# One core prepares byte offsets on ScalarE and lets SyncE fetch all 128 single table rows of a round

**Profile.** One profiled execution on the slowest core, in us unless ns is written; L12 is line 12 of the kernel. 1 busy time (PEld: TensorE's weight loads), 2 busy tenths in 40 slices (PEclk: granted clock), 3 DMA queues, 4 the chain that ended last, 5 costly groups with the idle time before them and its releaser, 6 DMA issues.

```text
span 4292.0 us, 57770 instructions
## 1 busy us (share of the span) xinstructions
PE 2160.5 (50%) x10204; PEld 1780.8 (41%) x10251; DVE 1223.2 (28%) x3115; ACT 439.7 (10%) x1390; POOL 1854.5 (43%) x1938
## 2 busy tenths in 40 slices
PE   8722223333334334544444445555556677787862
PEld 8622222222333223433333334344445566676741
DVE  9801111111212121222232223233333521111147
ACT  2000000000000000000000001010111121221203
POOL 0064444444444444544445444444444265555520
PEclk5566666666667667767777777777777899988976
DMA  5132222222222222222222222222222244444451
GB/s 204 63 95 60 59 59 65 66 65 64 71 71 64 70 60 62 73 66 71 71 67 74 63 62 72 69 67 74 68 71 69 66 132 136 143 141 135 144 177 60
DMA packets 211682, 361.84 MB, mean 84 GB/s; under 512 B 46696, under 2 KB 133558, under 8 KB 211534
## 3 DMA queue, kind: packets, MB, share of 16 engines
q0 software_dynamic: 92112, 226.49, 18.2%
q1 hardware_dynamic: 110266, 126.48, 9.3%
q10 hardware_dynamic: 9156, 7.48, 0.5%
HBM read 327.93 MB, written 57.52 MB: 90 GB/s over the span
## 4 chain that ended last, share of the span: by engine, by line
SPq 38%; issue 32%; PE 11%; another core or an unknown queue 8%; DVE 5%; DMA 3%; DVEq 2%; ACT 1%; ACTq 0%; PEld 0%; POOL 0%; PEldq 0%; POOLq 0%
SPq L420 25%; SPq L290 9%; SPq L417 4%; PE bank L1373 4%; PE bank L1379 4%; PE bank L1238 2%; DMA row_buf<-table 1%; DMA stage<-y 1%; DMA rng<-in_src_dram 1%; PE bank L1258 1%; ACT ring L737 1%; PE bank L1364 1%; DVE stage L839 0%; DVE acc L1156 0%
## 5 line engine op out<-in xcount | busy, mean ns | idle before, releaser
L516 POOL DMA_INDIRECT stage<-table,ring_idx x739 | 698.4, 945 | 1036.3 <-ACT ring_idx L638 732.6
L516 POOL DMA_INDIRECT ring<-table,ring_idx x792 | 748.8, 945 | 628.7 <-issue 228.4
L1258 PE MATMUL bank<-stage 128*128 128x257 f32 x1030 | 313.7, 470 | 741.8 <-ACT stage L702 590.0
L1258 PEld LDWEIGHTS bank<-stage 128*128 128x128 f32 x1030 | 245.0, 243 | 803.5 <-issue 689.1
L1258 PE MATMUL bank<-ring,hot 128*128 128x257 f32 x1056 | 298.2, 444 | 207.1 <-DVE hot L925 185.2
L1048 DVE TENSOR_TENSOR acc<-acc,bank 128x257 f32 x196 | 82.8, 423 | 987.5 <-remote 463.2
L1258 PEld LDWEIGHTS bank<-ring,hot 128*128 128x128 f32 x1056 | 235.3, 227 | 260.9 <-DVE hot L925 154.9
L1379 PE MATMUL bank<-stage,ring 128*128 128x256 f32 x976 | 256.3, 416 | 95.0 <-ACT ring L737 66.3
L551 POOL DMA_INDIRECT y<-ring,slots x192 | 197.1, 1026 | 228.5 <-DVE ring L1129 178.8
L1275 PE MATMUL bank<-ident,mS 128*128 128x128 f32 x98 | 30.6, 410 | 505.3 <-ACT mS L644 503.5
L1373 PE MATMUL bank<-ring,stage 128*128 128x128 f32 x1984 | 260.1, 290 | 38.0 <-issue 25.9
(11 more groups left out here) (231 smaller groups left out, 2924.2 us busy)
## 6 DMA issues: line engine op xcount, KB each, us to landing
stage<-in_L_gnn_w_dram SPq DMA_DIRECT2D x128, 512.0 KB
row_buf<-table SPq DMA_DIRECT2D x3072, 1.0 KB
stage<-table ACTq DMA_DIRECT2D x1024, 1.0 KB
ring<-table,ring_idx POOLq DMA_INDIRECT x792
y<-zeros SPq DMA_DIRECT2D x49, 256.0 KB, 2.1
stage<-y SPq DMA_DIRECT2D x14, 896.0 KB, 7.2
stage<-table,ring_idx POOLq DMA_INDIRECT x739
stage<-in_L_gnn_b_dram SPq DMA_DIRECT2D x64, 128.0 KB
```

Source lines behind the costliest of these rows:

```text
L516: pool.indirect_dma_start(out=ring(q)[:, j, 0:D], out_offset=None, in_=table[:, :], in_offset=bass.IndirectOffsetOnAxis(ap=ring_idx[:, q, ...
L1258: last = pe.matmul(bank[:, 0:D + 1], hots[:, j, :], ring(q)[:, j, :], start=j == 0, stop=j == n - 1)
```

**Timings so far.**

- time, median of 3 (lowest, highest): 4297.76 us (4293.56, 4300.29)
- the profiled execution: its time, its span: 4293.79 us, 4292.0 us
- busy PE / PE weight load / DVE / ACT / POOL: 2160.5 / 1780.8 / 1223.2 / 439.7 / 1854.5 us
- single rows issued by SP, by ACT: 3072, 1024, 1.0 KB each
- SP's first and last row issue: 211.0 us, 3316.9 us
- chain of waits, by engine: SPq 38%, issue 32%, PE 11%, unknown queue 8%, DVE 5%, DMA 3%
- chain of waits, by SP line: L420 (row DMA) 25%, L290 (row address) 9%, L417 (list into registers) 4%

**Computes.**

```python
ones = jnp.ones((src.shape[0],), feats.dtype)
deg_out = jnp.clip(jax.ops.segment_sum(ones, src, num_segments=n), 1.0)
deg_in = jnp.clip(jax.ops.segment_sum(ones, dst, num_segments=n), 1.0)
h = feats * jax.lax.rsqrt(deg_out)[:, None]
m = jax.ops.segment_sum(h[src], dst, num_segments=n) * jax.lax.rsqrt(deg_in)[:, None]
gc = m @ W_gc + b_gc
x = gc + (feats @ W_res + b_res)
core = _moe_ff(x, Wg, bg, w1, b1, w2, b2)
y = x + core
mean = jnp.mean(y, axis=0)
var = jnp.mean((y - mean) ** 2, axis=0)
return (y - mean) * jax.lax.rsqrt(var + BN_EPS) * gamma + beta
# around it: out = layernorm(x_in + the above)
```

**Modification.** SP now fetches all 128 rows into `row_buf`, and ScalarE issues none. The list of node numbers goes into one half-line instead of two; ScalarE multiplies it by 1,024 into `row_off` (two halves), and SP loads these byte offsets into registers, 32 at a time, and uses them as offsets into the table seen as bytes. ScalarE's copy into the ring is of 128 partitions instead of 96 and stands behind the second group of a step (the first round: the last) instead of the fourth, and it waits for the last addition of the round before. TensorE's wait for ScalarE's rows goes. The lists are fetched one round ahead, at the start of a round's fetch.

```diff
-        row_list = rng[0:1, :, 0:P].bitcast(I32)
+        row_list = rng[0:1, 0, 0:P].bitcast(I32)
+        row_off = sb("row_off", [1, 2, P], I32)
         row_buf = sb("row_buf", [P, 2, D])
+        row_bytes = row_buf[:, :, :].bitcast(U8)
+        table_bytes = table.rearrange("n d -> (n d)").bitcast(U8)
...
-        def row_of(eng, reg):
-
-            node = nc.s_assert_within(eng.snap(reg), 0, N - 1,
-                                      skip_runtime_bounds_check_because="the list of sources holds nodes")
-            return table[bass.ds(node, 1), :]
...
-            def fetch_rows(it, par):
-                sp.wait_ge(listed, it * 16 + 16)
+            def fetch_rows(it, par, final=False):
+                sp.wait_ge(offsets_ready, it + 1)
                 sp.sem_inc(sp_starts, 1)
-                for b in range(SP_ROWS // BLOCK):
-                    sp.load(row_regs, row_list[0:1, par, b * BLOCK:(b + 1) * BLOCK])
-                    for r in range(BLOCK):
-                        home = row_buf[b * BLOCK + r:b * BLOCK + r + 1, par, :]
-                        sp.dma_start(home, row_of(sp, row_regs[r])).then_inc(sp_rows[b], 16)
-                for b in range(SP_ROWS // BLOCK):
-                    sp.wait_ge(sp_rows[b], it * (16 * BLOCK) + 16 * BLOCK)
+                if not final:
+                    list_rows(it + 1)
+                for b in range(P // BLOCK):
+                    _, offsets = nc.values_load_multi_w_load_instructions(
+                        row_off[0:1, par, b * BLOCK:(b + 1) * BLOCK], engines=[mybir.EngineType.SP], min_val=0,
+                        max_val=(N - 1) * ROW_BYTES, skip_runtime_bounds_check_because="the list of sources holds nodes")
+                    for r, offset in enumerate(offsets):
+                        p = b * BLOCK + r
+                        sp.dma_start(row_bytes[p:p + 1, par, :], table_bytes[bass.ds(offset, ROW_BYTES)].rearrange("(o e) -> o e", o=1)
+                                     ).then_inc(sp_rows, 16)
+                sp.wait_ge(sp_rows, it * (16 * P) + 16 * P)
                 sp.sem_inc(rows_there, 1)
...
-                act.load(row_regs, row_list[0:1, bass.ds(par, 1), r0:r0 + ACT_ROWS])
-                for r in range(ACT_ROWS):
-                    act.dma_start(ring(ROW_Q)[r0 + r:r0 + r + 1, CPG - 1, 0:D], row_of(act, row_regs[r])).then_inc(act_rows, 16)
...
+            def offsets(r, par):
+                act.wait_ge(listed, r * 16 + 16)
+                act.sem_inc(act_starts, 1)
+                act.activation(row_off[0:1, par, :] if isinstance(par, int) else row_off[0:1, bass.ds(par, 1), :], row_list,
+                               ACT.Copy, scale=float(ROW_BYTES)).then_inc(offsets_ready, 1)
+
+            def place_rows(it, par, first):
+                if not first:
+                    act.wait_ge(acc_added, it * RING)
                 act.wait_ge(rows_there, it + 1)
                 act.sem_inc(act_starts, 1)
-                act.activation(ring(ROW_Q)[0:SP_ROWS, CPG - 1, 0:D], row_buf[0:SP_ROWS, bass.ds(par, 1), :],
-                               ACT.Copy).then_inc(rows_placed, 1)
+                act.activation(ring(ROW_Q)[:, CPG - 1, 0:D], row_buf[:, bass.ds(par, 1), :], ACT.Copy).then_inc(rows_placed, 1)
...
-                    if q < ACT_TURNS:
-                        fetch_rows(it, par, q, first)
-                    if q == ACT_TURNS - 1:
-                        place_rows(it, par)
+                    if first and q == 0:
+                        offsets(1, 1)
+                    if q == (ROW_Q - 1 if first else PLACE_Q):
+                        place_rows(it, par, first)
+                        if more:
+                            offsets(it + 2, par)
...
-                        pe.wait_ge(act_rows, it * (16 * (P - SP_ROWS)) + 16 * (P - SP_ROWS))
```

More of the change, by code:

```diff
@@ L8 @@
 U32 = mybir.dt.uint32
+U8 = mybir.dt.uint8
 I16 = mybir.dt.int16
@@ L39 @@
 BLOCK = 32
-SP_ROWS = 96
-ACT_ROWS = 8
-ACT_TURNS = (P - SP_ROWS) // ACT_ROWS
+ROW_BYTES = 4 * D
+PLACE_Q = 1
 MAIN = 3
@@ L231, in graph_moe_kernel @@
         code_ready = sem("code_ready")
-        listed, list_read, sp_starts = sem("listed"), sem("list_read"), sem("sp_starts")
-        sp_rows = [sem(f"sp_rows{b}") for b in range(SP_ROWS // BLOCK)]
-        rows_there, rows_placed, act_rows = sem("rows_there"), sem("rows_placed"), sem("act_rows")
+        listed, offsets_ready, sp_starts = sem("listed"), sem("offsets_ready"), sem("sp_starts")
+        sp_rows, rows_there, rows_placed = sem("sp_rows"), sem("rows_there"), sem("rows_placed")
         idx_ready = sem("idx_ready")
@@ L406, in weights, with list_rows @@
                 sp.dma_start(b2s[:, par, :], b2[bass.ds(e, 1), :].rearrange("o d -> (o d)").partition_broadcast(P)).then_inc(b2_in[par], 16)
-            row_regs = [sp.alloc_register(f"sp_row{r}") for r in range(BLOCK)]
-            def list_rows(it, par):
+            def list_rows(it):
                 at = it * (RING * CPG * P) + (ROW_Q * CPG + CPG - 1) * P
-                sp.dma_start(row_list[0:1, par, :], src[bass.ds(at, P)].rearrange("(o e) -> o e", o=1)).then_inc(listed, 16)
-            def fetch_rows(it, par):
-                sp.wait_ge(listed, it * 16 + 16)
+                sp.dma_start(row_list, src[bass.ds(at, P)].rearrange("(o e) -> o e", o=1)).then_inc(listed, 16)
+            def fetch_rows(it, par, final=False):
+                sp.wait_ge(offsets_ready, it + 1)
                 sp.sem_inc(sp_starts, 1)
-                for b in range(SP_ROWS // BLOCK):
-                    sp.load(row_regs, row_list[0:1, par, b * BLOCK:(b + 1) * BLOCK])
-                    for r in range(BLOCK):
-                        home = row_buf[b * BLOCK + r:b * BLOCK + r + 1, par, :]
-                        sp.dma_start(home, row_of(sp, row_regs[r])).then_inc(sp_rows[b], 16)
-                for b in range(SP_ROWS // BLOCK):
-                    sp.wait_ge(sp_rows[b], it * (16 * BLOCK) + 16 * BLOCK)
+                if not final:
[9 more added lines that the diff above has]
+                sp.wait_ge(sp_rows, it * (16 * P) + 16 * P)
                 sp.sem_inc(rows_there, 1)
@@ L426, in _ @@
             sp.wait_ge(nb_done, 1)
-            list_rows(0, 0)
+            list_rows(0)
             sp.wait_ge(table_first, 16)
@@ L430, in _ @@
             fetch_rows(0, 0)
-            list_rows(1, 1)
             fetch_rows(1, 1)
-            with sp.Fori(1, (STEPS - 1) // 2) as i:
+            with sp.Fori(1, (STEPS - 1) // 2 - 1) as i:
                 for par in range(2):
                     it = i * 2 + par
-                    sp.wait_ge(list_read, it - 1)
-                    list_rows(it, par)
                     sp.wait_ge(rows_placed, it - 1)
+                    sp.sem_inc(sp_starts, 1)
                     fetch_rows(it, par)
+            for par in range(2):
+                sp.wait_ge(rows_placed, STEPS - 4 + par)
+                fetch_rows(STEPS - 3 + par, par, par == 1)
             sp.wait_ge(slots_mm, 1)
@@ L679, in _, with step @@
             act.wait_ge(code_ready, 1)
[L681 to L692, removed]
-                act.load(row_regs, row_list[0:1, bass.ds(par, 1), r0:r0 + ACT_ROWS])
-                for r in range(ACT_ROWS):
-                    act.dma_start(ring(ROW_Q)[r0 + r:r0 + r + 1, CPG - 1, 0:D], row_of(act, row_regs[r])).then_inc(act_rows, 16)
-                if turn == ACT_TURNS - 1:
-                    act.sem_inc(list_read, 1)
-            def place_rows(it, par):
+            def offsets(r, par):
[6 more added lines that the diff above has]
+                    act.wait_ge(acc_added, it * RING)
                 act.wait_ge(rows_there, it + 1)
                 act.sem_inc(act_starts, 1)
-                act.activation(ring(ROW_Q)[0:SP_ROWS, CPG - 1, 0:D], row_buf[0:SP_ROWS, bass.ds(par, 1), :],
-                               ACT.Copy).then_inc(rows_placed, 1)
-            def step(it, first):
+                act.activation(ring(ROW_Q)[:, CPG - 1, 0:D], row_buf[:, bass.ds(par, 1), :], ACT.Copy).then_inc(rows_placed, 1)
+            def step(it, first, more=True):
                 par = 0 if first else nc.s_assert_within(act.snap(it & 1), 0, 1,
@@ L711, in step @@
                     group_ticks(it * RING + q)
-                    if q < ACT_TURNS:
-                        fetch_rows(it, par, q, first)
-                    if q == ACT_TURNS - 1:
-                        place_rows(it, par)
+                    if first and q == 0:
[4 more added lines that the diff above has]
+                            offsets(it + 2, par)
+            offsets(0, 0)
             step(0, True)
-            with act.Fori(1, STEPS - 1) as it:
+            with act.Fori(1, STEPS - 3) as it:
                 step(it, False)
+            with act.Fori(STEPS - 3, STEPS - 1) as it:
+                step(it, False, False)
             it = STEPS - 1
```

**Outcome.** The kernel now needs 1.8% more time.

The changed kernel takes 4380.59 us, median of 8 runs (4371.11 to 4389.31), against 4302.9 us before (8 runs); the ratio is 1.0178, with a 95% interval of 1.0158 to 1.0198. It is slower by 78 us, less than 2% but clear of the noise. The profiled execution took 4370.78 us, span 4369.0 us.

What follows compares the result with a forecast made beforehand. The prediction took SP's row issuing to bound the gather rounds: from 4302.9 us, 385 + 50 us less, less some 20 us for new waits on ScalarE's earlier copy, gives 3885 us, with a range of 3700 to 4290 us.

Steps and rivals of the forecast that it cites:

- What sets the pace: Gather rounds: SP sets the pace, 2.1 us a row while GpSimd issues indirect DMAs, 0.41 us otherwise; 96 us a round.
- One instruction per row: SP's rows: one instruction left, some 0.28 us fast and 0.7 us slow; a round takes about 80 us.
- With two instructions: SP's rows, a case towards the other side: two instructions per row, a round comes to 95 us and little changes.
- 16 us in each of 24 rounds: Gather rounds: about 80 us a round, 16 us less in some 24 rounds, 385 us of the sum.
- The new wait on ScalarE: ScalarE's earlier copy: new waits there take some 20 us off the saving.
- ScalarE freed of 32 issues: Last eight rounds, where ticks crowd and PE, DVE and ACT set the pace more than SP: 5 to 8 us less.

**Why the prediction was wrong.**

The forecast was 3885 us, faster by 10%; the change came out slower by 1.8%.

**What sets the pace: right, with one reading off.** The forecast had SP's row instructions set the length of a gather round, SP being slow while GpSimd issues indirect DMAs and quick otherwise, with 0.3 to 0.4 us from row to row. With half of the gathers left out, the changed kernel took 3717 us and a round 71.7 instead of 99.8 us, and SP's slow instructions, those followed by the next one only after 0.6 us or more, fell from 52 to 25 a round. But the forecast read a slow instruction as 0.7 us and 24 slow rows as 72 of them. In the kernel before, a round has 54 slow instructions, which take either 0.7 or 1.4 us to the next one's start, 1.03 us on average. (Its terms for that round, 24 rows of 2.1 us, 72 of 0.41 us and 14 us, add up to 94 us, not 96.)

**One instruction per row: wrong, and the largest missed term.** The forecast had both the address operation and the move go, which would give a round of 80 us. Only the address operation went: the trace has 4,096 moves beside 4,096 DMAs, and a slow move takes as long as a slow DMA, 1.10 against 1.09 us. With two instructions the forecast itself counted 95 us a round and little change, and that is what the rows alone brought: with ScalarE's copy put back behind the fourth group a round took 96.4 us and the kernel 4274 us, against 4303 before. By the forecast's own 16 us in each of 24 rounds this step is worth some 385 us, an estimate. With fixed addresses, where a row is the DMA alone, the kernel took 3817 us and a round 77.8 us; but there the loads of the offsets were gone as well, 7.9 us a round with the change. With them a round would be some 86 us, an estimate, so that one instruction per row gives 80 us isn't shown either.

**So where the saving went.** The byte offsets do pay: with SP at 96 rows, and the copy behind the fourth group, they brought the kernel to 4015 us (ratio 0.9363, 0.9314 to 0.9413). The other 32 rows, moved to SP as well, took it back to 4274 us. The two halves of the change nearly cancel: SP issues 256 row instructions in a round instead of 288 and one more 2 us load, and 52 to 54 of them are slow in either case. Moving all the rows to SP by node numbers, with the copy at its new place, took 4816 us, 513 us over the kernel before; taking off the 105 us of that place (below), an estimate, leaves some 400 us for the rows.

**The new wait on ScalarE: mis-sized, 20 us forecast, about 105 us measured, and this is the main cause of the slower time.** With the copy behind the second group instead of the fourth the kernel takes 4381 instead of 4274 us, and a ratio of 0.9934 to the kernel before becomes 1.0178. ScalarE's timeline with the change shows what stands behind the copy (in brackets the idle time before):

```profile
741.06 0.42 ACT L691 ACTIVATE stage<-row_buf 128x256 f32 x1 [75.18 <-SPq L421]
742.62 0.31 ACT L683 ACTIVATE row_off<-rng 1x128 int32 x1 [1.15 <-DMA rng<-in_src_dram]
742.84 0.19 ACT L637 ACTIVATE ring_idx<-srcT 128x8 int32 x1
743.91 0.21 ACT L637 ACTIVATE ring_idx<-srcT 128x8 int32 x1 [0.88 <-issue]
745.07 0.21 ACT L637 ACTIVATE ring_idx<-srcT 128x8 int32 x1 [0.95 <-issue]
```

ScalarE is idle for 75 us before the copy, and for the last 59 of them it stands in its wait for SP's rows (which L421 ends), not for the last addition that the copy now also asks for; the indices of the groups behind are made in a burst after it. GpSimd's gathers wait for these indices, and two effects are shown. At the end, where no more rows come, GpSimd has more gathers left when SP has finished: its last one ends 38 us after SP's last row, 11 us with the copy behind the fourth group, 4 us before, while from there to the expert weights it is 74 to 77 us in all three. And in the rounds GpSimd's gathers are bunched, runs of up to 39 instead of 24, and a round is 3.5 us longer (99.8 against 96.4 us). SP's slow instructions are about as many (52 against 54), but take 1.10 instead of 1.03 us on average, 1.6 us a round in all; the quick instructions take 1.3 us more and the loads 0.5 us. Why bunched gathers cost SP more than spread ones isn't settled: the runs show the order (behind the fourth, second and first group the ratios are 0.9934, 1.0178 and 1.0225), not the cause inside SP.

**ScalarE freed of 32 issues: mis-sized, 5 to 8 us a round forecast for the last eight rounds, about 2 us measured.** The last eight distances between round starts on SP are 93.1 us on average with the change, 92.6 us with the copy behind the fourth group and 94.9 us before. It doesn't outweigh the rest.

The Trainium skill, page "DMA: Bandwidth & Descriptors", section "Issuing engines are not separate DMA queues", says that starting DMAs on several engines at once only saves the sequencers' time to start them, which is usually small relative to the DMA itself. The trace agrees with the first half: the 16 DMA engines were busy for only 0.22 of the time from 446 to 2850 us, so transfers weren't the limit. The second half is not this kernel's case: a slow row's two instructions take 2.2 us, and the DMA of the last row of a round is there 1.28 us after its issue (at 1761.83 us). With the copy in the same place, giving ScalarE back 32 of the 128 rows took the kernel from 4274 to 4015 us.

**What to carry to other kernels.**

Where an engine's issuing sets the pace, count the instructions per item in the trace after an address change, and don't take the address arithmetic for gone: here a move was left, and it weighed as much as the DMA in the slow stretches. Change the cost of an item and the number of items apart; here one gained 6% and the other took nearly all of it back. Look for a late place in the loop for a blocking wait on an engine that also makes other engines' inputs: of the three places tried here the latest was the quickest. And when an experiment takes a dependence away, count in its trace what else went with it; here fixed addresses also took the loads.

**What had not been expected of the hardware.**

A register move of 29 ns (median) and a DMA issue of 225 ns both take 0.7 or 1.4 us to the next instruction's start on SP, 1.1 us on average, while GpSimd issues indirect DMAs, and in one stretch of the kernel with half of the gathers SP was quick again only 2.4 us after the last of them. So what counts there is the number of instructions, not their kind: per row, three and two of them gave rounds of 113.5 and 99.8 us with 128 rows. One gave 77.8 us, without the loads of the offsets.

SP isn't the only one. In the changed kernel, between 446 and 2850 us, ScalarE's register arithmetic (ALU_OP) takes 0.70 us (median of 113) in the gather runs, from 5 us behind a run's start on, and 0.04 us (median of 330) from 3 us behind a run's end on. VectorE's takes 0.045 us (median) in both, though its mean rises from 0.05 to 0.14 us. So ScalarE, too, is slowed while GpSimd gathers.
